# Softmax attention with its probabilities split on the near side and turned by DMA transposes

**Trace summary.** The page is one execution under the profiler, slowest core; times in us unless marked ns, Lnnn a source line. Parts: engine busy times, 40 slices in busy tenths (PEclk is TensorE's granted clock), DMA queues, the critical chain, the costliest instruction groups (busy, mean ns, idle before and its releaser), DMA issues. The chain is left out here.

```text
span 3051.4 us, 65356 instructions
## 1 busy us (share of the span) xinstructions
PE 2249.9 (74%) x16651; PEld 1806.5 (59%) x16651; DVE 2263.7 (74%) x8253; ACT 1823.8 (60%) x4872; POOL 1418.5 (46%) x1382
## 2 busy tenths in 40 slices
PE   2326788386223878704884999999999999998787
PEld 1216777365222777703662777777777777776465
DVE  4324667687332677857995999999999999998797
ACT  2213444254222444434652999999999999997554
POOL 3554555400664455633560444444444444444454
PEclk9999999798555999956996999999999999999899
DMA  4114333222113333350001443343334334432000
GB/s 157 40 56 108 101 101 104 85 79 78 42 42 84 107 99 105 93 172 9 0 0 53 95 96 90 90 96 93 87 93 96 90 90 97 97 88 62 11 21 25
DMA packets 277443, 238.98 MB, mean 78 GB/s; under 512 B 35732, under 2 KB 262868, under 8 KB 276484
## 3 DMA queue, kind: packets, MB, share of 16 engines
q1 hardware_dynamic: 254644, 196.20, 24.7%
q0 software_dynamic: 17408, 35.82, 3.7%
q10 hardware_dynamic: 5200, 4.84, 0.5%
HBM read 59.31 MB, written 44.24 MB: 34 GB/s over the span
## 5 line engine op out<-in xcount | busy, mean ns | idle before, releaser
L2191 POOL TENSOR_TENSOR p_prob<-p_prob,p_inverse 128x512 f32<-128x512 f32 x512 | 533.2, 1042 | 664.2 <-DVE p_inverse L2019 664.2
L2110 ACT ACTIVATE p_prob<-p_neg,p_neg_max 128x256 f32<-128x256 f32 x1024 | 512.0, 509 | 10.5 <-DVE p_neg_max L2013 9.1
L709 POOL DMA_INDIRECT rows_by_expert<-p_r_z,p_r_target x256 | 247.1, 965 | 373.5 <-DVE p_r_z L564 260.2
L1022 POOL DMA_INDIRECT results_by_token<-p_e_result,p_e_slot x288 | 284.5, 988 | 268.9 <-DVE p_e_result L965 192.0
L2023 DVE SCALAR_TENSOR_TENSOR p_probT<-p_t_ps,p_probT 128x512 f16<-128x512 f32 x512 | 352.5, 689 | 66.1 <-ACT p_probT L2116 50.0
L2013 DVE CUSTOM_DVE_ANT_0 p_neg<-p_s_ps,top_bias 128x256 f32<-128x256 f32 x1024 | 390.7, 419 | 12.5 <-PE p_s_ps L2263 11.9
L896 ACT ACTIVATE p_e_hT<-p_e_h_ps,p_b 128x256 f32<-128x256 f32 x576 | 230.7, 475 | 147.7 <-remote 83.8
L2116 ACT ACTIVATE p_probT<-p_t_ps 128x512 f16<-128x512 f32 x512 | 306.5, 599 | 19.9 <-issue 16.7
L859 PE MATMUL p_e_o_ps<-p_w,p_e_hT 128*128 x2304 | 299.9, 283 | 18.1 <-issue 16.4
L2272 PE MATMUL p_t_ps<-top_ident,p_prob 128*128 128x128 f32 x2048 | 310.8, 274 | 1.1 <-POOL p_prob L2191 0.9
L859 PEld LDWEIGHTS p_e_o_ps<-p_w,p_e_hT 128*128 128x128 f32 x2304 | 283.6, 199 | 25.7 <-issue 22.5
(11 more groups left out here) (281 smaller groups left out, 5820.6 us busy)
## 6 DMA issues: line engine op xcount, KB each, us to landing
p_k_stack<-p_qkT SPq DMA_DIRECT2D x512, 128.0 KB, 2.3
p_q_stack<-p_qkT SPq DMA_DIRECT2D x512, 64.0 KB
p_e_z<-rows_by_expert SPq DMA_DIRECT2D x144, 129.0 KB
p_e_affine<-p_affine SPq DMA_DIRECT2D x144, 128.0 KB
p_got<-results_by_token SPq DMA_DIRECT2D x64, 256.0 KB, 2.9
p_e_b<-p_b SPq DMA_DIRECT2D x144, 64.0 KB
results_by_token<-p_e_result,p_e_slot POOLq DMA_INDIRECT x288
p_r_w<-in_w SPq DMA_DIRECT2D x2, 2048.0 KB, 8.0
```

Source lines behind the costliest of these rows:

```text
L1022: pool.indirect_dma_start(dram_results, bass.IndirectOffsetOnAxis(ap=slot[q][:, t:t + 1], axis=0), result[q % 2][:, t, :], None).then_inc( ...
L2110: ins = act.activation(prob[k % PROBS][:, t, :], neg[k % 2][:, t, :], ACT.Exp, bias=neg_max[k % 2][:, t:t + 1], scale=-1.0, accum_out=tota ...
L2191: pool.tensor_tensor(prob[k % PROBS][:], prob[k % PROBS][:], inverse[k % PROBS][:].unsqueeze(2).to_broadcast([P, SEQ_TILES, SEQ]), ALU.mult)\
```

**Timings so far.**

| | before |
|---|---|
| median of 3 runs | 3048.72 us (3041.03 to 3053.75) |
| the profiled execution | 3053.21 us, span 3051.4 us |
| TensorE busy | 2249.9 us (74%) |
| VectorE busy | 2263.7 us (74%) |
| ScalarE busy | 1823.8 us (60%) |
| GpSimd busy | 1418.5 us (46%) |

**Reference program.**

```python
def _L1_attn_ref(hidden_states, w_q, w_k, w_v, w_o, rel_bias_table):   # 16 heads of 64
    q, k, v = shape(hidden_states @ w_q), shape(hidden_states @ w_k), shape(hidden_states @ w_v)
    scores = jnp.einsum('bhqd,bhkd->bhqk', q, k)
    scores = scores + compute_bias(rel_bias_table, S, S)
    attn = jax.nn.softmax(scores.astype(jnp.float32), axis=-1).astype(scores.dtype)
    ctx = jnp.einsum('bhqk,bhkd->bhqd', attn, v)
    ctx = jnp.transpose(ctx, (0, 2, 1, 3)).reshape(B, S, INNER)
    return ctx @ w_o
...
x = x + _L1_attn_ref(_layernorm(x, axis=-1), L1_attn_w_q, L1_attn_w_k, L1_attn_w_v, L1_attn_w_o, L1_attn_rel_bias_table)
```

**Modification.** GpSimd and the splitting engines now make the high and the low fp16 part of the probabilities before these are transposed: for even units GpSimd makes the high part and VectorE the low one, for odd units GpSimd normalises, ScalarE copies the high part and GpSimd subtracts for the low one. One DMA transpose per unit, issued by SyncE, turns both parts (128 x 1024 fp16) into `probT`, four buffers deep; the transposes on TensorE and their PSUM banks are gone, and the scores have those banks. The outputs come four units behind. The DMA copies that stacked queries and keys are gone: the scores of the two heads of a pair take three passes each, over the 64 rows of SBUF where each head lies, the two heads in turn. The scores of a pair are made four units ahead. Some semaphore counts, the tail after the loop and the removed lines that the kernel above shows are cut.

```diff
@@ -1668,7 +1668,9 @@
 HUGE = float(np.finfo(np.float32).max)
 QUAD = 4
 QUADS = HEADS // QUAD
-PROBS = 4
+PROBS = 8
+SCORES = 4
...
         keyT = m.sb("keyT", [P, 2, GN], F16)
         qkT = [m.sb(f"qkT{b}", [P, 2, 2, QUAD_PAIRS, GN], F16) for b in range(2)]
-        q_stack = [m.sb(f"q_stack{b}", [P, QUAD, GN], F16) for b in range(2)]
-        k_stack = [m.sb(f"k_stack{b}", [P, 2, QUAD, GN], F16) for b in range(2)]
         val = [m.sb(f"val{b}", [P, 2, GT, QUAD * D], F16) for b in range(2)]
         neg = [m.sb(f"neg{b}", [P, SEQ_TILES, SEQ]) for b in range(2)]
         neg_max = [m.sb(f"neg_max{b}", [P, SEQ_TILES]) for b in range(2)]
         prob = [m.sb(f"prob{b}", [P, SEQ_TILES, SEQ]) for b in range(PROBS)]
         total = [m.sb(f"total{b}", [P, SEQ_TILES]) for b in range(PROBS)]
         inverse = [m.sb(f"inverse{b}", [P, SEQ_TILES]) for b in range(PROBS)]
-        probT = [m.sb(f"probT{b}", [P, 2, SEQ_TILES, SEQ], F16) for b in range(2)]
+        parts = [m.sb(f"parts{b}", [P, 2, SEQ_TILES, SEQ], F16) for b in range(PROBS)]
+        probT = [m.sb(f"probT{b}", [P, 2, SEQ_TILES, SEQ_TILES, P], F16) for b in range(TURNS)]
+        scaled_inverse = [m.sb(f"scaled_inverse{b}", [P, SEQ_TILES]) for b in range(PROBS)]
         outT = [m.sb(f"outT{b}", [P, SEQ]) for b in range(GROUP_SEQS)]
 
-        s_ps = [m.ps(f"s_ps{b}", [P, SEQ_TILES, SEQ]) for b in range(2)]
-        t_ps = [m.ps(f"t_ps{b}", [P, SEQ_TILES, SEQ]) for b in range(2)]
+        s_ps = [m.ps(f"s_ps{b}", [P, SEQ_TILES, SEQ]) for b in range(SCORES)]
         o_ps = [m.ps(f"o_ps{b}", [P, 2, SEQ]) for b in range(GROUP_SEQS)]
         act_ps = m.ps("act_ps", [P, 512])
         v_ps = m.ps("v_ps", [P, QUAD * D])
...
+        s_done = [m.sem(f"s_done{h}") for h in range(2)]
+        max_ready, part_high = m.sem("max_ready"), [m.sem(f"part_high{h}") for h in range(2)]
+        part_low = [m.sem(f"part_low{h}") for h in range(2)]
+        turned = [m.sem(f"turned{b}") for b in range(TURNS)]
+        o_read, normalised, taken = m.sem("o_read"), m.sem("normalised"), m.sem("taken")
         exp_ready, inverse_ready = m.sem("exp_ready"), m.sem("inverse_ready")
...
         def kept(g, part, use):
...
@@ -1923,6 +1920,14 @@
             if k >= n:
                 return (i, k - n)
             return None if first_group(i) else (i - 1, k - n + GROUP_UNITS)
+
+        def pair_use(i, k):
+
+            return i * (GROUP_UNITS // 2) + (k // 2 + 1)
+
+        def turn_use(i, k):
+
+            return i * (GROUP_UNITS // TURNS) + (k // TURNS + 1)
 
         def follows(i, g):
 
@@ -1947,50 +1952,27 @@
 
             def keep_keys(i):
 
-                sp.wait_ge(s_done, i * GROUP_UNITS + 1)
+                sp.wait_ge(s_done[0], pair_use(i, 0))
+                sp.sem_inc(carried, 1)
                 sp.dma_start(keyT[:], zT[:]).then_inc(key_ready, 16)
 
-            def halves():
...
-                    sp.wait_ge(s_done, i * GROUP_UNITS + (g - 1) * UNITS)
+            def turn_parts(i, k):
+
+                sp.wait_ge(part_low[k % 2], pair_use(i, k))
+                sp.sem_inc(carried, 1)
+                if not early(i, k, TURNS):
+                    sp.wait_ge(o_read, i * GROUP_UNITS + (k - TURNS + 1))
                     sp.sem_inc(carried, 1)
-                for pair in range(QUAD_PAIRS):
...
-            def group(i, ahead):
+                sp.dma_start_transpose(probT[k % TURNS][:].rearrange("p a t c q -> p (a t c) q"),
+                                       parts[k % PROBS][:].rearrange("p a t n -> p (a t n)")).then_inc(turned[k % TURNS], 16)
+
+            def group(i):
                 keep_keys(i)
-                for g in range(1, QUADS):
...
-            group(GROUPS - 1, False)
+                for k in range(GROUP_UNITS):
+                    turn_parts(i, k)
+
+            group(0)
+            loop_groups(sp, 1, GROUPS, group)
 
         @block.vector
         def _(v):
@@ -2005,12 +1987,12 @@
             def biased_max(i, k):
 
                 h = quad_of(k) * QUAD + k % QUAD
-                v.wait_ge(s_done, i * GROUP_UNITS + (k + 1))
+                v.wait_ge(s_done[k % 2], pair_use(i, k))
                 if not early(i, k, 2):
                     v.wait_ge(exp_ready, i * GROUP_UNITS + (k - 1))
                 v.sem_inc(max_begun, 1)
                 for t in range(SEQ_TILES):
-                    ins = v.tensor_tensor_reduce(neg[k % 2][:, t, :], s_ps[k % 2][:, t, :], bias[:, t, h, :], -1.0 / SCORE_SCALE, HUGE,
+                    ins = v.tensor_tensor_reduce(neg[k % 2][:, t, :], s_ps[k % SCORES][:, t, :], bias[:, t, h, :], -1.0 / SCORE_SCALE, HUGE,
                                                  ALU.add, ALU.min, neg_max[k % 2][:, t:t + 1])
                 ins.then_inc(max_ready, 1)
 
@@ -2018,10 +2000,12 @@
                 v.wait_ge(exp_ready, i * GROUP_UNITS + (k + 1))
                 v.reciprocal(inverse[k % PROBS][:], total[k % PROBS][:]).then_inc(inverse_ready, 1)
 
-            def keep_low_probT(i, k):
-                v.wait_ge(probT_high, i * GROUP_UNITS + (k + 1))
-                v.scalar_tensor_tensor(probT[k % 2][:, 1, :, :], t_ps[k % 2][:], PROB_SCALE, probT[k % 2][:, 0, :, :],
-                                       ALU.mult, ALU.subtract).then_inc(probT_low, 1)
+            def low_part(i, k):
+                v.wait_ge(part_high[0], pair_use(i, k))
+                for t in range(SEQ_TILES):
+                    ins = v.scalar_tensor_tensor(parts[k % PROBS][:, LOW, t, :], prob[k % PROBS][:, t, :],
+                                                 scaled_inverse[k % PROBS][:, t:t + 1], parts[k % PROBS][:, HIGH, t, :], ALU.mult, ALU.subtract)
+                ins.then_inc(part_low[0], 1)
 
             def keep_low_second(i, g, n):
                 v.wait_ge(v_high, v_number(i, g, n) + 1)
@@ -2050,20 +2034,19 @@
                     has_next = g + 1 < QUADS or ahead
                     if k == Z_UNIT + 1 and ahead:
                         keep_low_z(i + 1)
-                    before = unit_before(i, k, 1)
-                    if before:
-                        keep_low_probT(*before)
+                    if k + 3 < GROUP_UNITS or ahead:
+                        biased_max(*unit_behind(i, k, 3))
+                    if has_next:
+                        (keep_low_second if j % 2 else keep_low_first)(*follows(i, g), j // 2)
+                    if k % 2 == 1:
+                        low_part(i, k - 1)
                     if k + 1 < GROUP_UNITS or ahead:
                         invert(*unit_behind(i, k, 1))
-                    if has_next:
...
-                    if k == 0 and not first:
+                    if k == 2 and not first:
                         add_output(i - 1, 0)
-                    if k == 4 and not first:
+                    if k == 6 and not first:
                         add_output(i - 1, 1)
-                    if k == 5 and not first:
+                    if k == 7 and not first:
                         statistics_behind(i - 1)
 
             chain.restart()
@@ -2102,19 +2084,21 @@
                     ins = act.activation(z[:, r:r + 1, :], x_res[:, t, :], ACT.Identity, bias=shift[:, t], scale=norms.rstd[:, t])
                 ins.then_inc(z_ready, 1)
 
+            def high_part(i, k):
+                act.wait_ge(normalised, pair_use(i, k))
+                if not early(i, k, PROBS):
+                    act.wait_ge(turned[k % TURNS], 16 * turn_use(i, k - PROBS))
+                act.activation(parts[k % PROBS][:, HIGH, :, :], prob[k % PROBS][:], ACT.Copy).then_inc(part_high[1], 1)
+
             def exponent(i, k):
                 act.wait_ge(max_ready, i * GROUP_UNITS + (k + 1))
                 if not early(i, k, PROBS):
-                    act.wait_ge(turned, i * GROUP_UNITS + (k - PROBS + 1))
+                    act.wait_ge(part_low[k % 2], pair_use(i, k - PROBS))
                 for t in range(SEQ_TILES):
                     ins = act.activation(prob[k % PROBS][:, t, :], neg[k % 2][:, t, :], ACT.Exp, bias=neg_max[k % 2][:, t:t + 1],
                                          scale=-1.0, accum_out=total[k % PROBS][:, t:t + 1])
                 ins.then_inc(exp_ready, 1)
 
-            def keep_high_probT(i, k):
-                act.wait_ge(turned, i * GROUP_UNITS + (k + 1))
-                act.activation(probT[k % 2][:, 0, :, :], t_ps[k % 2][:], ACT.Copy, scale=PROB_SCALE).then_inc(probT_high, 1)
-
             def take_high_z(number):
                 act.wait_ge(act_done, number + 1)
                 act.activation(zT[:, 0, :], act_ps[:], ACT.Copy, scale=Z_SCALE).then_inc(high_ready, 1)
@@ -2130,7 +2114,7 @@
                 act.activation(high, v_ps[:], ACT.Copy, scale=scale).then_inc(v_high, 1)
 
             def keep_output(i, b):
-                act.wait_ge(o_done[b], i + 1)
+                act.wait_ge(o_read, i * GROUP_UNITS + ((QUADS - 1) * UNITS + (b + 1) * QUAD))
                 if not first_group(i):
                     act.wait_ge(o_turned[b], i)
```

(157 more changed lines are left out.)

9 lines of the change are left out of this document (removed).

**After the run.** The kernel now needs 0.93% more time.

The changed kernel took 3073.1 us (median of 10 runs, 3059.5 to 3078.3) against 3043.7 us for the kernel before (10 runs): a ratio of 1.0093 with a 95% interval of 1.0069 to 1.0117. It is slower by about 29 us; the forecast was 2,920 us.

What follows compares the result with a forecast made beforehand. It took TensorE, ScalarE and VectorE, meeting near 1.8 to 2.0 us a unit, as the bound: 1.96 us instead of 2.216 over 512 units, 131 us less, minus about 6 us of tail; likeliest 2,920 us, range 2,850 to 3,080.

Steps and rivals of the forecast that it cites:

- TensorE's need: Softmax attention: without four fp32 transposes and with six half-height score matmuls, TensorE needs 1.65 to 2.0 us a unit.
- The busy times of the others: Softmax attention, per unit: ScalarE 1.82 us, VectorE 1.77 us, GpSimd at most 1.6 us, up from 1.04.
- the estimated 0.4: VectorE in the softmax attention: an estimated 0.4 us for a half-size operation, two of them every second unit.
- So three engines meet near 1.8 to 2.0 us: Softmax attention: TensorE, ScalarE and VectorE all come to need about 1.8 to 2.0 us a unit.
- I expect 1.96 us a unit: Softmax attention: 1.96 us a unit instead of 2.216, over 512 units 131 us less, minus about 6 us of longer tail.
- Once-per-group work: Softmax attention: given no term of its own; the sum takes busy times per unit and about 6 us of longer tail.
- The strongest way to the other side: DMA transposes of 256 KB at half the copies' rate or below: about 2.5 us a unit, near 3,195 us; chance of slower 0.23.

**Why the prediction was wrong.**

**The cause, outright.** The change freed 69 us of TensorE's 400, but put the splitting of the probabilities on a circle of waits: GpSimd waits for VectorE's reciprocal, ScalarE's high part for GpSimd, VectorE's projection copy for ScalarE, and the next reciprocal stands behind that copy and the low part in VectorE's list. One round takes 8.55 us for four units, 2.14 us each, while each engine is idle for about a sixth of the time or more. With the reciprocal moved up in VectorE's list, and nothing else, the kernel took 3018.1 us, 0.9922 of the kernel before, where the changed kernel took 1.0093 of it: about 54 us, and a gain instead of a loss. With the circle opened at another place, ScalarE's high part put behind its exponential and copy, it took 3030.0 us, 0.9963. The circle isn't the whole miss: 2.14 us is still less than the 2.22 us before. The stage's 1161.6 us are 1,096 us of such rounds and some 66 us more (an estimate, 1161.6 - 512 x 2.14), which lie in the turns with work that comes once per group.

**TensorE's need, forecast at 1.65 to 2.0 us a unit.** Right. The transposes are gone. From the first of twelve half-height score matmuls at 2200.76 to the next instruction at 2201.53 it is 0.77 us, 0.064 us each where whole ones stood 0.11 apart; so the halves overlap in part, and six take 0.38 us where four took 0.44. TensorE was busy 330.7 of 400 us, 1.88 us a unit.

```profile
2200.76 0.83 PE L2272 MATMUL p_s_ps<-p_qkT 64*128 64x256 f16 x12
```

**The busy times of the others.** ScalarE was forecast at 1.82 us a unit and had 1.85 (326.05 / 176); GpSimd at most 1.6, had 1.57; VectorE 1.77, had 1.90, since a half-size low part took 0.49 us and not the estimated 0.4, and two of them fall on every second unit. The terms were nearly right. VectorE's miss is 0.13 us a unit, 0.09 of it from the low part, but it was not full either.

**"So three engines meet near 1.8 to 2.0 us", and with it "I expect 1.96 us a unit".** This step failed. It took the busiest engine for the pace, as if each could work on whatever is ready, and had no term for waits that close a circle: 2.14 us a unit instead of 1.96 is some 92 us over 512 units. They work through fixed lists, and where the list of A waits for B, B's for C and C's for A, the round counts, not the share of any engine. In the kernel before TensorE was full (399.7 of 400 us), and its share did tell the pace. The busy shares of 0.82, 0.83 and 0.83 afterwards are the mark of it: no resource is full, and the time isn't the DMA's either.

**Once-per-group work.** The sum treated the next group's z (normalising, transposing and splitting it), statistics and output as part of the busy times, and put the time that they hold up the others at nothing. This step failed too. Before, the kernel caught up after them. GpSimd's normalising in the trace before, in order of time:

```profile
2198.64 1.04 POOL L2191 TENSOR_TENSOR p_prob<-p_prob,p_inverse 128x512 f32<-128x512 f32 x1 [1.13 <-DVE p_inverse L2019]
2202.29 1.04 POOL L2191 TENSOR_TENSOR p_prob<-p_prob,p_inverse 128x512 f32<-128x512 f32 x1 [2.60 <-DVE p_inverse L2019]
2204.24 1.04 POOL L2191 TENSOR_TENSOR p_prob<-p_prob,p_inverse 128x512 f32<-128x512 f32 x1 [0.91 <-DVE p_inverse L2019]
```

A turn of 3.65 us is followed by one of 1.95, and three more of 1.94 to 1.95 follow it, below the mean of 2.22: time is made good. The same in the trace after, for every second unit:

```profile
2218.07 0.93 POOL L2190 TENSOR_SCALAR p_prob<-p_prob,p_inverse 128x256 f32<-128x256 f32 x2
...
2224.49 0.94 POOL L2190 TENSOR_SCALAR p_prob<-p_prob,p_inverse 128x256 f32<-128x256 f32 x2
...
2228.67 0.94 POOL L2190 TENSOR_SCALAR p_prob<-p_prob,p_inverse 128x256 f32<-128x256 f32 x2
```

A pair of 6.42 us is followed by one of 4.18, about half a plain round: nothing is made good. The circle is not the only reason: with the early reciprocal a pair of 6.04 us is followed by one of 3.95, a plain one there. With the work on z left out of the loop, the stage was 27.9 us shorter, and with the early reciprocal as well again 29.0 us.

**The strongest way to the other side, that the DMA transposes set the pace.** The forecast of a loss named the wrong cause for the right side. A transpose of 256 KB landed in 3.1 us and the queues were 0.62 busy. With only the high part turned, half the bytes, the stage was 9 us shorter, and together with the early reciprocal also 9 us. The latency was not hidden: TensorE's waits for the transposes, 52 us at matmuls and 96 us at weight loads, are the largest in its list. Cut to 21 and 58 us, they gave back no more than those 9 us.

**What stays open.** The forecast lay some 158 us below the outcome (129 less against 29 more). The early reciprocal gives back 54 us, leaving out z as well some 25 more (2984.2 beside 3033.5 us). The trace of the run with both shows where the other 79 us lie. Eleven of a group's sixteen pairs take about 4.0 us (3.97 to 4.05 in nearly every group), 2.00 us a unit and close to the forecast's 1.96; from 2219.6 to 2259.6 us, ten such pairs, VectorE was busy 37.9 of 40.0 us. The 0.04 us a unit are some 20 us over 512 units. The rest, some 61 us of the stage (1084.9 - 512 x 2.00), is in the other turns: one of about 6.9 us at the turn of the loop, and three of 4.4 to 4.7 us soon after. No run took their causes apart. Candidates are the stop of ScalarE at the turn of the loop (up to 3.2 us a group with both edits, 1.5 in the changed kernel) and the statistics and outputs of each group; and in the plain pairs VectorE's low part and GpSimd, which slow each other once the circle no longer keeps them apart.

**What to carry to other kernels.**

When a change takes the load off the one full engine, don't put the next busiest engine in its place in the sum: follow the hand-overs between the lists for one round back to the operation that you started from, and divide that round by the units that it brings. Work that comes once per group is a term of its own, unless the trace shows that the time is made good after it. A small operation on which others wait (here a reciprocal of 0.16 us, worth 54 us) goes in its list ahead of the operations that wait for those others. And a wait of the engine that has become idle, long as it may be, isn't the cause until shortening it has shortened the kernel.

**What the hardware showed.**

- A DMA transpose of 128 x 1024 fp16 from SBUF to SBUF held its issuing engine for 1.23 us and landed 3.1 us after issue; with half the columns it landed after 2.4 us. One queue kept up with one every 2.2 us, at a median of 3.2 us to landing with the early reciprocal.
- Score matmuls over 64 rows, the two halves in turn into different PSUM banks, started 0.064 us apart at a granted clock of 1.00, where those over 128 rows stood 0.11 apart: 1.7 times as many. The Trainium skill, "TensorEngine Tiling (Array Packing)", section "Theoretical Speedup", gives up to twice for a contract dimension of 64. The trace stays a little below.
- VectorE's low part (two inputs from SBUF) took a median of 477 ns in the changed kernel, where GpSimd mostly stood still beside it, and 611 ns with the early reciprocal, where GpSimd ran; GpSimd's subtraction took 1158 and 1318 ns. The Trainium skill, "SBUF — State Buffer", section "Summary: rules for kernel authors", says that where such a VectorE instruction meets a GpSimd instruction that reads SBUF, the second one fully blocks until the first has finished. The traces agree that they contend, but both only got longer, by 134 and 160 ns (28% and 14%), less than one operation of the other.
